# The last pair of a graph layer written outside the loop, its gates by batch, its last half in two parts

## What was changed

The loop stops before the last pair, which has an order of its own on all engines. Its gates are made by graph ("batch") and not by even and odd positions. The second graph's z has two parts of 256 columns, each with its own accumulator; its blend, transpose, statistics and normalisation go in these two parts, the normalisation on VectorE, and each part has its own store. The blend of the last pair is `4 * x + (tanh_z - 1) * (x - cand)`, with `x - cand` made on GpSimd. In all pairs the halves of the `x_hi`, `x_lo`, `xc_hi` and `xc_lo` tiles change places. The cut diff, in the order of the file (index helpers, sync, tensor, scalar, vector, gpsimd):

```diff
         def cols(h):
-            return slice(h * H, (h + 1) * H)
+            return slice((1 - h) * H, (2 - h) * H)
...
         PS_Y = [ps_acc[:, :], ps_misc[:, 0, :]]
+        LAST_R = [ps_ma[:, :], ps_dist[:, 1, :]]
+        LAST_Z = ps_misc[:, 0, :]
+        LAST_GI = [ps_ac[:, :], ps_b[:, :]]
+        LAST_GH = [ps_misc[:, 1, :], ps_dist[:, 0, :]]
+        LAST_Y = ps_ma[:, :]
+        END_Z = [ps_misc[:, 1, 0:Q], ps_acc[:, 0:Q]]
+        END_Y = [ps_dist[:, 0, 0:Q], ps_ac[:, 0:Q]]
...
+        def of_pair(a, b):
+            return of_batch(a.rearrange("p (e n) -> p e n", e=2), b)
+        def last_x(b):
+            return x[LAST % 3][:, :, b * Q:(b + 1) * Q].rearrange("p e (t s) -> p e s t", s=2)
+        def est(a):
+            return a.rearrange("p (e s t) -> p e s t", e=2, s=2)
+        def st(a):
+            return a.rearrange("p (s t) -> p s t", s=2)
...
-            for h in range(2):
-                store(NP - 1, h)
-            for h in range(2):
-                sp.wait_ge(out_stored[h], 16 * NP)
+            sp.wait_ge(out_made, half(LAST, 0))
+            sp.dma_start(out[2 * LAST, :, :, :], o_nat[:, 0:NCH, :]).then_inc(out_stored[0], 16)
+            for e in range(2):
+                sp.wait_ge(end_out_made, e + 1)
+                sp.dma_start(out[2 * LAST + 1, :, 2 * e:2 * e + 2, :], o_nat[:, NCH + 2 * e:NCH + 2 * e + 2, :]
+                             ).then_inc(out_stored[1], 16)
+            sp.wait_ge(out_stored[0], 16 * NP)
+            sp.wait_ge(out_stored[1], 16 * (NP + 1))
...
                 weight_matmul(PS_R[h], W_HH, *x2, True, False)
                 if h == 0:
                     pe.wait_ge(xc_lo_made, half(p, 0))
-                elif p + 1 < NP:
...
                 weight_matmul(PS_Z[h], W_IH_NMP + 1, *nmp, False, True).then_inc(z_done, 1)
+            def last_gate(dst, i, tile, b, start, stop):
+                hi, lo = tile
+                return weight_matmul(est(dst), i, of_pair(hi, b), of_pair(lo, b), start, stop)
+            last_xs = (x_hi[:, LAST % 2, :], x_lo[:, LAST % 2, :])
+            last_xc = tuple(a[:, :, :].rearrange("p e n -> p (e n)") for a in (xc_hi, xc_lo))
+            last_nmp = tuple(a[:, :, :].rearrange("p e n -> p (e n)") for a in (nmp_hi, nmp_lo))
+            def last_gh(b):
+                if b == 1:
+                    pe.wait_ge(att_made, chunk(LAST, CH - 2))
+                last_gate(LAST_GH[b], W_HH + 2, last_xs, b, True, True).then_inc(gh_done, 1)
+            def last_r(b):
+                if b == 0:
+                    pe.wait_ge(b_part_made, pair(LAST))
+                else:
+                    pe.wait_ge(odd_att_lo_made, every_other(LAST, CH - 1))
+                pe.wait_ge(xc_lo_made, half(LAST, 1))
+                pe.wait_ge(nmp_lo_made, batch(LAST, b))
+                last_gate(LAST_R[b], W_HH, last_xs, b, True, False)
+                last_gate(LAST_R[b], W_IH_X, last_xc, b, False, False)
+                last_gate(LAST_R[b], W_IH_NMP, last_nmp, b, False, True).then_inc(r_done, 1)
+            def last_gi(b):
+                pe.wait_ge(xc_lo_made, half(LAST, 1))
+                pe.wait_ge(nmp_lo_made, batch(LAST, b))
+                last_gate(LAST_GI[b], W_IH_X + 2, last_xc, b, True, False)
+                last_gate(LAST_GI[b], W_IH_NMP + 2, last_nmp, b, False, True).then_inc(gi_done, 1)
+            def last_z():
+                pe.wait_ge(out_made, half(LAST - 1, 1))
+                pe.wait_ge(xc_lo_made, half(LAST, 1))
+                pe.wait_ge(nmp_lo_made, batch(LAST, 0))
+                last_gate(LAST_Z, W_HH + 1, last_xs, 0, True, False)
+                last_gate(LAST_Z, W_IH_X + 1, last_xc, 0, False, False)
+                last_gate(LAST_Z, W_IH_NMP + 1, last_nmp, 0, False, True).then_inc(z_done, 1)
+            def end_z(e):
+                if e == 0:
+                    pe.wait_ge(gh_n_made, half(LAST, 0))
+                pe.wait_ge(nmp_lo_made, batch(LAST, 1))
+                for i, (hi, lo) in ((W_HH + 1, last_xs), (W_IH_X + 1, last_xc), (W_IH_NMP + 1, last_nmp)):
+                    last = weight_matmul(st(END_Z[e]), i, of_pair(hi, 1)[:, e], of_pair(lo, 1)[:, e],
+                                         i == W_HH + 1, i == W_IH_NMP + 1)
+                last.then_inc(end_z_done, 1)
+            def last_turn_y():
+                pe.wait_ge(y_made, half(LAST, 0))
+                for i in range(NCH):
+                    first = i % 2 * P
+                    last = nc.tensor.transpose(LAST_Y[:, i * P:(i + 1) * P],
+                                               x[LAST % 3][:, i // 2, first:first + P], ident[:, :])
+                last.then_inc(y_turned, 1)
+            def end_turn_y(e):
+                pe.wait_ge(end_y_made, e + 1)
+                for i in range(2):
+                    first = Q + i * P
+                    last = nc.tensor.transpose(END_Y[e][:, i * P:(i + 1) * P],
+                                               x[LAST % 3][:, e, first:first + P], ident[:, :])
+                last.then_inc(end_y_turned, 1)
...
-            for h in range(2):
-                turn_y(NP - 1, h)
+            kernel_chunk(LAST, 0)
+            turn_y(LAST - 1, 0)
+            conv_a1(LAST)
+            kernel_chunk(LAST, 1)
+            kernel_chunk(LAST, 2)
+            conv_a2(LAST)
+            conv_ma(LAST)
+            conv_mc(LAST)
+            kernel_chunk(LAST, 3)
+            conv_mb(LAST)
+            conv_c1(LAST)
+            kernel_chunk(LAST, 4)
+            kernel_chunk(LAST, 5)
+            conv_c2(LAST)
+            kernel_chunk(LAST, 6)
+            conv_b1(LAST)
+            conv_b2(LAST)
+            neighbours(LAST, 0)
+            last_gh(0)
+            kernel_chunk(LAST, 7)
+            turn_y(LAST - 1, 1)
+            last_gh(1)
+            last_r(0)
+            last_gi(0)
+            neighbours(LAST, 1)
+            last_z()
+            last_r(1)
+            last_gi(1)
+            last_turn_y()
+            end_z(0)
+            end_z(1)
+            end_turn_y(0)
+            end_turn_y(1)
...
+            def end_gate_z(e):
+                act.wait_ge(end_z_done, e + 1)
+                nc.scalar.activation(END_Z[e], END_Z[e], ACT.Tanh, bias=half_bias[:, 1:2], scale=0.5
+                                     ).then_inc(end_tanh_z_made, 1)
...
-            gate_z(NP - 1, 1)
-            candidate(NP - 1, 1)
-            for h in range(2):
-                normalise(NP - 1, h)
+            kernel_exp(LAST, 0)
+            kernel_exp(LAST, 1)
+            kernel_exp(LAST, 2)
+            hi_att(LAST, 0)
+            hi_att(LAST, 1)
+            main_conv(LAST)
+            gate_z(LAST - 1, 1)
+            kernel_exp(LAST, 3)
+            hi_att(LAST, 2)
+            hi_att(LAST, 3)
+            candidate(LAST - 1, 1)
+            kernel_exp(LAST, 4)
+            kernel_exp(LAST, 5)
+            hi_att(LAST, 4)
+            hi_att(LAST, 5)
+            hi_conv(LAST, 0)
+            normalise(LAST - 1, 0)
+            kernel_exp(LAST, 6)
+            hi_conv(LAST, 1)
+            hi_nmp(LAST, 0)
+            hi_att(LAST, 6)
+            kernel_exp(LAST, 7)
+            gate_r(LAST, 0)
+            take_gh(LAST, 0)
+            hi_att(LAST, 7)
+            normalise(LAST - 1, 1)
+            candidate(LAST, 0)
+            hi_nmp(LAST, 1)
+            take_gh(LAST, 1)
+            gate_z(LAST, 0)
+            gate_r(LAST, 1)
+            candidate(LAST, 1)
+            end_gate_z(0)
+            end_gate_z(1)
+            normalise(LAST, 0)
...
+                nc.vector.scalar_tensor_tensor(out=xc_lo[:, 1 - h, :], in0=src[:, :], scalar=0.0,
+                                               in1=xc_hi[:, 1 - h, :].bitcast(F32), op0=ALU.max, op1=ALU.subtract
                                                ).then_inc(xc_lo_made, 1)
...
+            def last_blend_cand():
+                dve.wait_ge(cand_diff_made, 1)
+                dve.wait_ge(tanh_z_made, half(LAST, 0))
+                nc.vector.scalar_tensor_tensor(out=LAST_Z, in0=LAST_Z, scalar=1.0, in1=cand, op0=ALU.subtract,
+                                               op1=ALU.mult).then_inc(cand_part_made, 1)
+            def last_blend():
+                dve.wait_ge(cand_part_made, half(LAST, 0))
+                for e in range(2):
+                    xs = last_x(0)[:, e]
+                    last = nc.vector.scalar_tensor_tensor(out=xs, in0=xs, scalar=4.0, in1=est(LAST_Z)[:, e],
+                                                          op0=ALU.mult, op1=ALU.add)
+                last.then_inc(y_made, 1)
+            def end_blend_cand(e):
+                dve.wait_ge(cand_diff_made, 2)
+                dve.wait_ge(end_tanh_z_made, e + 1)
+                nc.vector.scalar_tensor_tensor(out=END_Z[e], in0=END_Z[e], scalar=1.0, in1=cand[:, e * Q:(e + 1) * Q],
+                                               op0=ALU.subtract, op1=ALU.mult).then_inc(end_cand_part_made, 1)
+            def end_blend(e):
```

(230 more changed lines are left out.)

33 lines of the change are left out of this document (16 added, 17 removed).

## What the kernel has to compute

```python
h = relu(bn1(conv1d_1(x)));  x_conv = relu(bn2(conv1d_17(h)) + x)
s = x @ w_se.T + b_se
A = exp(-|s_n - s_m|^2) * mask
x_nmp = A @ relu(x @ w_msg.T + b_msg)
gi = concat(x_conv, x_nmp) @ w_ih.T + b_ih;  gh = x @ w_hh.T + b_hh
r = sigmoid(gi_r + gh_r);  z = sigmoid(gi_z + gh_z)
n = tanh(gi_n + r * gh_n)
out = layernorm(x + (1 - z) * n + z * x)
```

## Baseline

| | us |
|---|---|
| median of 3 runs (346.11 to 346.29) | 346.28 |
| the profiled execution's own time | 346.89 |
| its span in the profile | 345.1 |
| TensorE busy (PE) | 320.8, 93% |
| VectorE busy (DVE) | 250.7, 73% |
| ScalarE busy (ACT) | 218.4, 63% |
| GpSimd busy (POOL) | 179.4, 52% |
| chain that ended last | PE 89%, DVE 5%, ACT 2%, POOL 1%, DMA 1%, issue 1% |

### Profiler output for the unedited kernel

The page is one execution under the profiler, slowest core; times in us unless marked ns, Lnnn a source line. Parts: engine busy times, 40 slices in busy tenths (PEclk is TensorE's granted clock), DMA queues, the critical chain, the costliest instruction groups (busy, mean ns, idle before and its releaser), DMA issues.

```text
span 345.1 us, 5570 instructions
## 1 busy us (share of the span) xinstructions
PE 320.8 (93%) x1928; PEld 283.8 (82%) x1928; DVE 250.7 (73%) x481; ACT 218.4 (63%) x395; POOL 179.4 (52%) x249
## 2 busy tenths in 40 slices
PE   1669999999999999999999999999999999999961
PEld 1558888998889988899889988899889988898850
DVE  2778987976688657976688757976787757986562
ACT  3368665678476767578467666578566676667333
POOL 4045785187705893187804893177803894146003
PEclk9969999999999999999999999999999999999995
DMA  6700180015300540006300550016300430001001
GB/s 203 315 0 2 54 310 11 0 33 213 123 0 3 209 157 2 0 12 233 122 3 1 190 177 3 0 15 231 122 0 2 151 128 27 2 1 64 0 0 61
DMA packets 11931, 27.42 MB, mean 79 GB/s; under 512 B 896, under 2 KB 9472, under 8 KB 9856
## 3 DMA queue, kind: packets, MB, share of 16 engines
q1 hardware_dynamic: 11904, 27.08, 22.5%
HBM read 22.88 MB, written 4.19 MB: 78 GB/s over the span
## 4 chain that ended last, share of the span: by engine, by line
PE 89%; DVE 5%; ACT 2%; POOL 1%; DMA 1%; issue 1%; SPq 0%; ACTq 0%; POOLq 0%; DVEq 0%
PE ps_ac L404 6%; PE ps_ac L405 6%; PE ps_ac L406 6%; PE ps_b L404 5%; PE ps_b L406 5%; PE ps_b L405 5%; PE ps_acc L404 5%; PE ps_acc L405 5%; PE ps_acc L406 5%; PE ps_ma L404 4%; PE ps_ma L406 4%; PE ps_ma L405 4%; PE ps_dist L459 4%; PE ps_misc L435 4%; PE ps_misc L404 4%; PE ps_misc L406 3%
## 5 line engine op out<-in xcount | busy, mean ns | idle before, releaser
L1261 POOL TENSOR_TENSOR att_lo<-att,att_hi 128x512 fp32r<-128x512 f32 x32 | 42.1, 1317 | 76.5 <-ACT att_hi L725 76.5
L717 ACT ACTIVATE ps_dist<-ps_dist 128x512 f32<-128x512 f32 x64 | 35.6, 586 | 33.8 <-PE ps_dist L459 33.8
L404 PE MATMUL ps_ac<-ph_hi,w_hi 128*128 128x256 f32 x136 | 39.9, 293 | 0.3 <-DVE a_part L990 0.3
L405 PE MATMUL ps_ac<-ph_lo,w_hi 128*128 128x256 f32 x136 | 39.1, 288 | 0.0
L406 PE MATMUL ps_ac<-ph_hi,w_lo 128*128 128x256 f32 x136 | 39.0, 287 | 0.0
L968 DVE TENSOR_TENSOR ps_dist<-ps_dist,mask 128x512 f32<-128x512 f32 x32 | 22.2, 693 | 11.4 <-ACT ps_dist L717 11.4
L404 PE MATMUL ps_b<-ph_hi,w_hi 128*128 128x256 f32 x104 | 30.0, 288 | 0.0
L406 PE MATMUL ps_b<-ph_hi,w_lo 128*128 128x256 f32 x104 | 29.5, 283 | 0.0
L405 PE MATMUL ps_b<-ph_lo,w_hi 128*128 128x256 f32 x104 | 29.4, 283 | 0.0
L404 PEld LDWEIGHTS ps_ac<-ph_hi,w_hi 128*128 128x128 f32 x136 | 26.5, 195 | 1.5 <-issue 0.5
L405 PEld LDWEIGHTS ps_ac<-ph_lo,w_hi 128*128 128x128 f32 x136 | 26.4, 194 | 0.8
(11 more groups left out here) (236 smaller groups left out, 1034.9 us busy)
## 6 DMA issues: line engine op xcount, KB each, us to landing
mask<-in_maskT SPq DMA_DIRECT2D x16, 1024.0 KB, 5.0
out_dram<-staged SPq DMA_DIRECT2D x16, 256.0 KB, 2.2
x<-in_xT SPq DMA_DIRECT2D x5, 512.0 KB, 4.5
staged<-in_xT SPq DMA_DIRECT2D x2, 512.0 KB, 5.5
staged<-in_conv SPq DMA_DIRECT2D x1, 576.0 KB, 6.2
staged<-in_gate SPq DMA_DIRECT2D x1, 576.0 KB, 3.8
x<-in_xT SPq DMA_DIRECT2D x2, 256.0 KB, 3.4
staged<-in_conv SPq DMA_DIRECT2D x1, 512.0 KB, 5.2
```

The costliest lines, as they stand in the source:

```text
L404: nc.tensor.matmul(dst, lhs_hi, rhs_hi, start=start, stop=False)
L405: nc.tensor.matmul(dst, lhs_hi, rhs_lo, start=False, stop=False)
L717: nc.scalar.activation(ps_dist[:, c % 2, :], ps_dist[:, c % 2, :], ACT.Exp, scale=-1.0).then_inc(kern_made, 1)
L1261: tt(att_lo[:, k, :], att[:, c // 2 % 2, :], att_hi[:, k, :].bitcast(F32), ALU.subtract).then_inc(even_att_lo_made, 1)
```

## Measured

New time over old: 0.989, so faster.

The changed kernel takes 342.14 us (median of 4 runs, 341.42 to 343.14), the kernel before in the same comparison 346.19 us. The ratio is 0.989, with a 95% interval of 0.9873 to 0.9908: faster by 4.05 us.

A forecast was written before the change was run, and what follows sets the result against it. TensorE was taken to bound the kernel up to the last gates, with a serial tail behind. r 2.3 us earlier and a tail of 12.7 for 13.1 gave 2.7 us, less 0.5 for stalls: 344.1 us, range 343.0 to 345.4.

The forecast's parts named there:

- TensorE is full up to the last gates, and adds no stall: Up to the last gates: matmul follows matmul at 0.23 us until 333.23, and the change adds almost no TensorE work.
- The 0.5 us set aside for stalls: On TensorE: allowance for waits the new order may add, at first graph's r and second message sums; gain becomes 2.2 us.
- the 2.3: Second graph's r, ahead of its candidate product and z: complete at about 329.7, 2.3 us earlier than before.
- The danger named for the other side: Last pair's rearranged convolution and chunks: TensorE waits 3 us or more, giving 347.0 us; slower by over 0.2% had chance 0.07.
- Only the order counts: Last pair's gates: almost no TensorE work is added, so the order of products decides; r complete 2.3 us earlier.
- The prediction's own sum: Tail from r: blend steps until +6.3, statistics and powers +9.5, second normalisation +10.0, store +12.7.
- The tail grows by x - candidate on GpSimd: Tail behind r: grows at this one place, by about 1.35 us, judged by a like-sized addition of 1.32.
- The tail of 12.7 us from the end of r: From r complete to the span's end: 12.7 us in place of 13.1, so the span would end at 342.4.

## Looking back

### Why the direction was right and the size too small

**The main cause.** The end of this kernel is a serial chain behind the last gates, and the change took waits out of it: from the end of the last z to the end of the span it takes 7.7 us instead of 11.7, though VectorE's work there fell only from 5.21 to 4.53 us. The last z itself comes 0.5 us later. Most of the gain, 2.36 of 3.49 us in the last pair, lies between the last blend step and the last normalisation (5.97 to 3.61 us). Two things make most of it. First, the statistics and aggregates of the part that is ready early (1.3 us of VectorE) run while the second graph's candidate and x - candidate are made, and its power runs beside the second graph's blend. In the kernel before they stood in the chain: GpSimd worked on the first half's power and shift until 339.4, while the second half's aggregates were ready at 339.05. With the first graph's statistics put back behind the second graph's blend, the last pair of the changed kernel took 1.85 us more. Second, the second graph goes in two parts, so that transposes, statistics, powers and normalisation overlap: in one piece the last pair took 1.80 us more. A smaller part was not taken out alone: the second graph is normalised on VectorE, which subtracts the mean itself, so the step from the end of the power to the start of the normalisation took 0.03 us (337.43 to 337.46) for 0.32 (340.68 to 341.00).

Each loss is that of one feature taken from the whole. With the order of the products (2.35, of which 0.25 is a slower TensorE clock at the transposes) they sum to 6.0 us for a gain of 3.5, so they share the same time and can't be added.

**TensorE is full up to the last gates, and adds no stall.** That was right, and more so than the prediction said. TensorE was busy for 35.99 of the last pair's 36.00 us up to the last z. The 0.5 us set aside for stalls was not needed. The r of the second graph came 2.06 us earlier and not 2.3, but that is no stall: the 2.3 compares two ends that were read in two ways, r's as the row shows it (332.00) and z's by the spacing of the matmuls (333.23; the row shows 333.40). With both read from the rows it is 2.1. The danger named for the other side, 3 us of waiting in the rearranged pair, did not come.

**"Only the order counts": r earlier by 2.3 us is the gain.** This step failed as an explanation. With the kernel before given the order r, candidate product, z in its last half and nothing else, r's tanh began 2.0 us earlier and the time stayed (346.3 against 346.21 us, ratio 0.9999, 0.9984 to 1.0014; the last pair 0.35 us shorter), because VectorE then waited 1.93 us for the tanh of a full-width z. Yet the order is needed: with z put ahead of r in the changed kernel the last pair took 2.35 us more. So it pays only together with the shortened tail behind it. Which feature of that tail is the one that it needs no run shows. The prediction's own sum had the shortening, about 2.3 us between the last blend step and the last normalisation (2.36 measured), and spent most of it on a longer way from r to the last blend step, without naming it as the gain.

**The tail grows by x - candidate on GpSimd, about 1.35 us.** Its duration was right (1.30), and from the end of r to the last blend step the tail did grow by 1.31 us, from 4.54 to 5.85. But this is not the price of the new form alone. VectorE waited 0.93 us for the difference before the first part's blend. But the difference ended at 333.13 and the tanh of the last part of z at 333.18, and the last part's blend began at 333.51; without the difference it could have begun about 0.3 us sooner, by an estimate from these rows. With the old form of the blend in its place, which needs two more VectorE passes, the last blend step ended 0.34 us later and the last pair took 43.70 us for 43.67.

**The tail of 12.7 us from the end of r.** This is the term of the sum that failed, together with the 0.5 us for stalls: the tail took 11.67 us (328.73 to 340.4), 1.03 less. Until the last blend step 6.3 us were expected and 5.85 measured. Of these 0.45 us, 0.2 lie ahead of the blend (4.40 for 4.6 until the difference ends), and the rest is VectorE's: four passes of 256 columns, reckoned at 0.4 each, start every 0.32 to 0.35 us. The Trainium skill, in "Perfetto Trace Analysis", section "Optimizing Scalar/DVE Operations", says of VectorE's overhead for each instruction that the profile shows about twice of what keeps the engine busy, since one half overlaps the next instruction; these rows agree that a part overlaps (0.42 shown, 0.33 apart). From there to the last normalisation 3.7 were expected and 3.61 measured. The store was taken at 2.7 us, near the old 2.6, and took 2.2 (338.19 to 340.4). The last one is 128 KB and no longer 256; with one undivided store of 256 KB the same stretch took 2.46 us (339.94 to 342.4), so by these rows the size accounts for about half of the 0.5 us.

**What lay outside the range.** The forecast was 344.1 us (343.0 to 345.4), the result 342.14. The tail is 1.03 us of the miss; the stall allowance of 0.5 less the 0.24 by which r came short is 0.26. The gain in the last pair is 3.49 us and the measured one 4.05. The remaining 0.56 is within the scatter of this program: the kernel before ranged from 345.37 to 347.19 us in 22 runs, and the kernels here reach the last pair at 296.73 to 297.99 us whatever was changed at the end. The median of the changed kernel rests on four runs, three of 341.42 to 342.15 us and one of 343.14. With the new tile layout alone the kernel before took 346.49 us (ratio 1.0005), so the layout is not the reason. That the scatter explains the 0.56 fully is argued, not shown.

Not tried was the kernel with gates by even and odd positions and all else as changed, so what the split by graph itself is worth stays open.

### What to carry to other kernels

Where an engine is full until the last product and only a serial tail follows, write the last iteration out by itself: take everything that belongs to earlier parts (here statistics and powers of the first graph) out of the tail's queues, and cut the last part so that engines alternate on two pieces. Before crediting an earlier start of one input, ask when the other one arrives: in the kernel before, r 2 us earlier was worth nothing while z came as late as ever. The Trainium skill says in "Perfetto Trace Analysis", section "Optimizing Scalar/DVE Operations", that breaking up instructions can let work complete sooner where VectorE and ScalarE are not saturated but make others wait; undoing the two pieces here cost 1.80 us, which agrees.

### What the runs showed of the hardware

- A GpSimd power of 128x2 took 0.70 us and of 128x4 1.01 us, so half of it costs 70%. Two halves one after the other would take longer than the whole; they pay here because the first runs beside VectorE's work on the second part.
- A store of 256 KB took 2.1 us from issue to landing and one of 128 KB 1.7, in the DMA view of the changed kernel's end.
- TensorE's four last transposes took 1.12 us in the kernel before, at a granted clock of 0.50 (1.2 GHz), after an idle time of 2.76 us, and other groups of four took 0.60 at 1.00 (2.4 GHz). After 1.61 us of idle time in the changed kernel, and after 2.34 with the second graph in one piece, the clock was still 1.00. In the kernel before the slow transposes cost next to nothing: they ended at 337.71, and VectorE was busy with the first half's aggregates until 337.75.
- The eight warm-up matmuls at the start took 2.91 us in the kernel before and 2.30 in the changed one, and 2.36 to 3.54 in the experiments, with the same code. The first matmul began at 6.53 to 7.17 us. This is where the runs' scatter of about 1 us begins. The granted clock goes with it: its mean from 24 to 60 us was 1.00 in the three traces that reached the last pair first (296.73 to 297.07 us), 0.99 at 297.30 and 297.48, 0.98 at 297.58 and 297.94, and 0.97 at 297.99. What sets the length of the warm-up, the traces don't tell.
- The same shows in the times. Of the 22 runs of the kernel before, the nine with a mean granted clock of 0.981 took 345.37 to 346.30 us and the thirteen with 0.977 or 0.978 took 346.36 to 347.19. With z ahead of r in the changed kernel, six runs at 0.983 took 344.00 to 344.66 us and four at 0.978 or 0.979 took 345.02 to 345.88.
